# Eight-core macaron block: 128-row tiles and ten attention steps in place of 256-row halves and twelve, with every engine's program written out

## The edit

- Rows are worked in four tiles of 128. The front (first spectral stage, norms, projections) takes them as units of one, one and two tiles; everything behind attention goes tile by tile.
- Attention has ten steps: five groups of blocks, (0 to 3), (4 to 6), (7 to 9), (10 to 12), (13 to 15), each with both pairs of quads in turn.
- Each engine's program is a written-out list of calls in place of a loop with placed extras.
- The first tile's spectral matmul takes centred rows and the uncentred weights; VectorE squares its result. The angle reduction is shorter.
- All `fill` matmuls and all `keep_warm` behind the projections are gone; 22 `keep_warm` are left ahead of attention, of 51 in all before.
- The first tile's attention output is normalised on VectorE ahead of the maxima of step 8, but on TensorE `attn_T(0)` stands behind `score(8)` and `score(9)`, and the rest of that tile's output side behind it.

Shown are the steps' constants, the new helpers that copy and split, parts of the ScalarE and VectorE programs around attention's second half, the two hidden projections, the whole new TensorE program, and the calls of unread matmuls that it replaces.

```diff
-FILL = (5, 5, 3, 3, 3, 3, 3, 3, 3, 0, 3, 3)
-GROUPS = (((0, 1, 2, 3), (4, 5), (6, 7)), ((8, 9, 10), (11, 12, 13), (14, 15)))
-STEPS = tuple((hf, a, g) for hf in range(HALVES) for a in range(2) for g in range(3))
+UNITS = ((0, 1), (1, 2), (2, 4))
+GROUPS = ((0, 1, 2, 3), (4, 5, 6), (7, 8, 9), (10, 11, 12), (13, 14, 15))
+STEPS = tuple((g, a) for g in range(len(GROUPS)) for a in range(2))
+SLOT = (0, 4, 0, 4, 0)
+PIECES = (((0, 4, 0),), ((4, 3, 0), (0, 1, 3)), ((1, 2, 0), (4, 2, 2)), ((6, 1, 0), (0, 3, 1)))
+COMPLETE = (2, 6, 8, 10)
+POOL_NORMS, POOL_GATES, POOL_POWERS = 2, 2, 2
...
+            def o_copy(t):
+                act.wait_ge(pv_done, COMPLETE[t])
+                src = OUT_BANK.rearrange("p (a n) -> p a n", a=2)
+                for slot, n, to in PIECES[t]:
+                    ins = activation(o_sb[:, t, :, BQ * to:BQ * (to + n)], src[:, :, BQ * slot:BQ * (slot + n)], ACT.Copy)
+                ins.then_inc(o_out, 1)
...
+            def split_heads(k, c):
+                act.wait_ge(*((roped_dve[0], 1) if k == 0 else (roped_pool[0], k)))
+                lo, hi = UNITS[k]
+                src = rope[:, 0, cols(k)].rearrange("p (j n) -> p j n", n=BQ)
+                activation(q_heads[:, TJ * lo:TJ * hi, c, :], src, ACT.Copy, scale=qmask[:, c:c + 1]).then_inc(heads_act, 1)
+
+            def spread_values(n, c):
+                act.wait_ge(v_mm, (2, 3)[n])
+                src = V_BANK[n][:, 0:2 * P].rearrange("p (a d) -> p a d", d=HD)
+                dst = v_heads[:, 2 * TJ * n:2 * TJ * (n + 1)].rearrange("p j i (c e) -> p (j i) c e", c=4)
+                activation(dst[:, :, c, 0:HD], src, ACT.Copy, scale=vmask[:, c:c + 1]).then_inc(vbd_ready, 1)
...
+            split_heads(0, 0)
+            split_heads(0, 1)
+            split_heads(0, 2)
+            spread_values(0, 0)
+            spread_values(0, 1)
+            spread_values(0, 2)
+            spread_values(0, 3)
+            normedT(2)
+            split_heads(1, 0)
+            split_heads(1, 1)
+            split_heads(1, 2)
+            split_heads(1, 3)
+            exp(0, 0)
+            exp(0, 1)
+            exp(1, 0)
+            exp(1, 1)
+            split_heads(2, 0)
+            split_heads(2, 1)
+            split_heads(2, 2)
+            split_heads(2, 3)
+            exp(2, 0)
+            exp(2, 1)
+            exp(3, 0)
+            spread_values(1, 0)
+            exp(3, 1)
+            spread_values(1, 1)
+            o_copy(0)
+            spread_values(1, 2)
+            spread_values(1, 3)
+            exp(4, 0)
+            exp(4, 1)
+            exp(5, 0)
+            exp(5, 1)
+            exp(6, 0)
+            exp(6, 1)
+            exp(7, 0)
+            exp(7, 1)
+            attn_T(0)
+            o_copy(1)
+            exp(8, 0)
+            exp(8, 1)
+            h_ln(0)
+            h_exp(0)
...
+            def square():
+
+                dve.wait_ge(spec_mm[0], 1)
+                v.tensor_copy(spectrum[:], SPEC_BANK[0][:, 0:2 * P]).then_inc(sq_dve, 1)
+                dve.wait_ge(sq_dve, 1)
+                v.tensor_tensor(sq[:, 0, 0], spectrum[:], spectrum[:], ALU.mult).then_inc(sq_dve, 1)
...
+            normalise(0)
+            turn(6, 0)
+            maximum(8, 0)
+            maximum(8, 1)
+            turn(6, 1)
+            turn(7, 0)
+            residual(0)
+            turn(7, 1)
+            h_stats_(0)
             normalise(1)
+            maximum(9, 0)
+            maximum(9, 1)
+            turn(8, 0)
+            turn(8, 1)
+            clamp_up(0)
+            turn(9, 0)
+            residual(1)
+            weight_up(0)
+            turn(9, 1)
+            h_stats_(1)
+            normalise(2)
             sum_x2(0)
+            x2_stats_(0)
+            normalise(3)
             clamp_up(1)
             weight_up(1)
+            residual(2)
+            h_stats_(2)
+            residual(3)
+            h_stats_(3)
+            norm2(2)
+            x3_(0)
+            norm2(3)
...
+            def hidden(t):
+                pe.wait_ge(n2T_out, t + 1)
+                for c in range(CHUNKS):
+                    ins = mm(UP_BANK[t][:, c * P:(c + 1) * P], w1[:, c * P:(c + 1) * P], n2T[:, tile_cols(t)], start=True, stop=True)
+                ins.then_inc(up_mm, 1)
+
+            def hidden_gate(t):
+                for c in range(CHUNKS):
+                    ins = mm(GATE_BANK[t][:, c * P:(c + 1) * P], w3[:, c * P:(c + 1) * P], n2T[:, tile_cols(t)], start=True, stop=True)
+                ins.then_inc(gate_mm, 1)
...
+            keep_warm(6, OUT_BANK)
+            turned_x(0)
+            turned_x(1)
+            turned_x(2)
+            keep_warm(1, S3)
+            centred_x()
+            keep_warm(1, S3)
+            centred_weights()
+            spectral_first()
+            spectral(1)
+            spectral(2)
+            keep_warm(12, TURN_BANK)
             normedT(0)
+            keep_warm(2, TURN_BANK)
+            normedT(1)
             project(0, 0)
             project(0, 1)
             values(0)
+            values(1)
+            project(1, 0)
+            project(1, 1)
             score(0)
+            normedT(2)
             score(1)
+            project(2, 0)
+            shift(0, 0)
+            shift(0, 1)
+            shift(1, 0)
+            project(2, 1)
+            shift(1, 1)
+            score(2)
+            score(3)
+            shift(2, 0)
+            weigh(0)
+            shift(2, 1)
+            shift(3, 0)
+            values(2)
+            shift(3, 1)
+            score(4)
+            weigh(1)
+            score(5)
+            shift(4, 0)
+            shift(4, 1)
+            weighedT(0)
+            weigh(2)
+            score(6)
+            shift(5, 0)
+            shift(5, 1)
+            weigh(3)
+            score(7)
+            shift(6, 0)
+            shift(6, 1)
+            weigh(4)
+            shift(7, 0)
+            shift(7, 1)
+            score(8)
+            score(9)
+            attn_T(0)
+            weigh(5)
+            project_out(0)
+            shift(8, 0)
+            shift(8, 1)
+            weighedT(1)
+            weigh(6)
+            weigh(7)
+            shift(9, 0)
+            normed2T(0)
+            shift(9, 1)
+            attn_T(1)
+            hidden(0)
+            hidden_gate(0)
+            project_out(1)
+            weigh(8)
+            weighedT(2)
+            weigh(9)
+            project_down(0)
+            normed2T(1)
+            turned_x2(0)
             weighedT(3)
             hidden(1)
+            spectral_2(0)
+            hidden_gate(1)
+            attn_T(2)
+            attn_T(3)
+            project_out(2)
+            project_out(3)
+            normed2T(2)
             project_down(1)
+            hidden(2)
+            normed2T(3)
+            hidden_gate(2)
+            hidden(3)
+            hidden_gate(3)
+            turned_x2(1)
+            project_down(2)
+            spectral_2(1)
+            turned_x2(2)
+            project_down(3)
+            spectral_2(2)
+            turned_x2(3)
+            spectral_2(3)
...
-            keep_warm(4)
-            keep_warm(6)
-            keep_warm(16)
-            keep_warm(2)
-            keep_warm(7, TURN_BANK)
-            fill(4)
-                fill(FILL[u])
-            keep_warm(2, WARM_TAIL)
-            keep_warm(1, WARM_TAIL)
-            keep_warm(4, WARM_TAIL)
-            keep_warm(1, SCORE_BANK[3])
-            keep_warm(5, WARM_TAIL)
-            keep_warm(2, WARM_TAIL)
-            keep_warm(1, WARM_TAIL)
```

More of the change, by code:

```diff
@@ new lines, in build @@
+        up = sb("up", [P, TILES, PADDED])
+        sig = sb("sig", [P, TILES, PADDED])
+        weighted = sb("weighted", [P, TILES, PADDED])
+        gated = sb("gated", [P, TILES, PADDED])
+        x2 = sb("x2", T2)
+        x3 = sb("x3", T2)
+        ps = ctx.enter_context(nc.psum_tensor("ps", [P, 8, 512], FP32))
+        S0, S1, S2, S3, OUT_BANK, TURN_BANK, X, Y = (ps[:, i, :] for i in range(8))
+        SCORE_BANK = (S0, S1, S2, S3)
+        XT_BANK = (X, OUT_BANK, TURN_BANK)
+        XC_BANK = Y
@@ new lines, in build @@
+        MEAN_BANK = S0
+        SPEC_BANK = (S1, S2, S3)
+        YN_BANK = (X, X, Y)
+        PROJ_BANK = ((OUT_BANK, Y), (Y, Y), (Y, TURN_BANK))
+        V_BANK = (X, Y)
+        ATTN_BANK = (X, S0, X, S2)
+        WO_BANK = (Y, S1, Y, S3)
+        N2_BANK = (X, S0, X, S2)
+        UP_BANK = (Y, S1, Y, S3)
+        GATE_BANK = (X, S0, X, S2)
+        DOWN_BANK = (Y, S1, Y, S3)
+        X2T_BANK = (X, S0, X, S2)
+        SPEC2_BANK = (Y, S1, Y, S3)
+        x_in = tuple(sem(f"x_in_{k}") for k in range(len(UNITS)))
@@ L203, in corners @@
         def corners(bank, n):
-            whole = bank[:, 0:BQ]
-            return bass.AP(whole.tensor, whole.offset, [whole.ap[0], [WIN, n], [P, 2], [1, BQ]])
+            first = bank[:, 0:BQ]
+            return bass.AP(first.tensor, first.offset, [first.ap[0], [WIN, n], [P, 2], [1, BQ]])
         @block.sync
```

(292 more changed lines are left out.)

842 lines of the change are left out of this document (363 added, 479 removed).

## The program it belongs to

```python
def spectral(x):                       # called as _L0_ffn_ref
    real = x @ cos(theta + theta_noise)          # 128 x 128
    imag = x @ sin(phi + phi_noise)
    return sqrt(real * real + imag * imag)

x = x + 0.5 * spectral(layernorm(x))             # x is (8, 512, 128)
y = layernorm(x)
n1 = layernorm(y) * g1 + b1
q, k, v = n1 @ wq, n1 @ wk, n1 @ wv              # 16 heads of 8
q, k = rope(q), rope(k)
mask = (j <= i) & (i - j <= 128)                 # causal, window of 128
probs = softmax(where(mask, q @ k.T / sqrt(8), -inf))
h = y + (probs @ v) @ wo
n2 = layernorm(h) * g2 + b2
x = x + h + (silu(n2 @ w1) * (n2 @ w3)) @ w2     # hidden width 352
out = x + 0.5 * spectral(layernorm(x))
```

## Baseline

| what | value |
|---|---|
| time, median of 3 runs | 95.11 us (94.78 to 95.13) |
| the profiled execution | 95.16 us, slowest core's span 93.4 us |
| spans of the 8 cores | 90.1 to 93.4 us |
| TensorE busy | 76.3 us (82%) |
| VectorE busy | 52.5 us (56%) |
| ScalarE busy | 39.6 us (42%) |
| GpSimd busy | 14.2 us (15%) |

### Its profile

How to read it: one execution, slowest core, us unless ns; L and a number is a source line. 1 busy time by engine, 2 the same in 40 slices (tenths; PEclk the granted TensorE clock), 3 DMA queues, 4 the chain that set the end, 5 groups by cost and what they waited for, 6 DMA issues and landing times.

```text
span 93.4 us, 1988 instructions; the slowest of 8 cores (90.1 to 93.4 us)
## 1 busy us (share of the span) xinstructions
PE 76.3 (82%) x810; PEld 53.5 (57%) x810; DVE 52.5 (56%) x138; ACT 39.6 (42%) x95; POOL 14.2 (15%) x30
## 2 busy tenths in 40 slices
PE   1679896899979999999999699619997988949600
PEld 0135642656765878877788478408787764817300
DVE  0084546693997299566768471852360664684240
ACT  2218585740243166761343060351393157570540
POOL 6004130037000390000000000180008030000000
PEclk9999999999999999999999957997599999999995
DMA  0889300000000000000000000000000000001001
GB/s 2 256 191 296 143 0 0 0 11 0 0 0 0 7 0 0 7 4 0 7 0 0 0 0 7 0 0 0 0 0 7 0 0 0 0 19 37 0 0 56
DMA packets 1672, 2.45 MB, mean 26 GB/s; under 512 B 128, under 2 KB 1152, under 8 KB 1664
## 3 DMA queue, kind: packets, MB, share of 16 engines
q1 hardware_dynamic: 1376, 1.70, 6.2%
q10 hardware_dynamic: 288, 0.63, 2.6%
HBM read 2.07 MB, written 0.26 MB: 25 GB/s over the span
## 4 chain that ended last, share of the span: by engine, by line
PE 68%; ACT 12%; DVE 8%; DMA 5%; issue 2%; POOL 2%; DVEq 0%
PE ps L753 12%; PE ps L785 10%; PE ps L825 6%; PE ps L677 6%; PE ps L765 5%; DMA xt<-x 5%; PE ps L703 5%; PE ps L716 4%; PE ps L672 4%; PE ps L682 4%; PE ps L843 3%; ACT sig L298 3%; PE ps L799 2%; ACT mag L298 2%; PE ps L742 2%
## 5 line engine op out<-in xcount | busy, mean ns | idle before, releaser
L298 ACT ACTIVATE prob<-ps 128x320 f32<-128x320 f32 (+2 forms) x24 | 10.9, 505 | 18.3 <-PE ps L765 18.3
L677 PE MATMUL ps<-ident_b 128*128 128x512 bf16 x51 | 15.1, 429 | 1.9 <-POOL ident_b L232 1.9
L547 DVE TENSOR_REDUCE nmax<-ps 128x2 fp32r<-128x320 f32 (+2 forms) x24 | 12.6, 568 | 4.3 <-PE ps L753 4.1
L560 DVE STREAM_TRANSPOSE prob_T<-prob 128x320 f32<-128x320 f32 (+2 forms) x24 | 12.9, 576 | 2.3 <-ACT prob L298 2.2
L753 PE MATMUL ps<-k_rope,q_heads 32*128 32x160 f32 (+4 forms) x128 | 11.7, 309 | 0.0
L785 PEld LDWEIGHTS ps<-prob_T,v_heads 128*36 128x36 f32 x288 | 9.7, 120 | 2.8 <-issue 2.4
L785 PE MATMUL ps<-prob_T,v_heads 128*36 128x64 f32 (+3 forms) x288 | 11.0, 230 | 0.0
L753 PEld LDWEIGHTS ps<-k_rope,q_heads 32*128 32x128 f32 x128 | 8.9, 187 | 2.2 <-issue 1.7
L677 PEld LDWEIGHTS ps<-ident_b 128*128 128x128 bf16 x51 | 5.3, 107 | 7.0 <-POOL ident_b L232 1.9
L825 PE MATMUL ps<-n2T,late_sb 128*128 128x256 f32 x24 | 7.4, 472 | 1.1 <-ACT n2T L298 1.1
L765 PE MATMUL ps<-nmax,ident_r 128*128 128x320 f32 (+2 forms) x24 | 8.1, 419 | 0.0
(11 more groups left out here) (91 smaller groups left out, 99.9 us busy)
## 6 DMA issues: line engine op xcount, KB each, us to landing
late_sb<-late SPq DMA_DIRECT2D x1, 640.0 KB, 9.5
cos_sin<-tables SPq DMA_DIRECT2D x1, 512.0 KB, 8.4
qkv_sb<-qkv ACTq DMA_DIRECT2D x1, 358.0 KB, 7.0
raw<-angles ACTq DMA_DIRECT2D x1, 256.0 KB, 4.2
xt<-x SPq DMA_DIRECT2D x2, 128.0 KB, 5.8
out<-x SPq DMA_DIRECT2D x2, 128.0 KB, 1.8
```

The costliest lines, as they stand in the source:

```text
L298: return nc.scalar.activation(*a, **k)
L547: v.tensor_reduce(nmax[:, u, b, 0:n], SCORE_BANK[2 * (u % 2) + b][:, 0:n * cols].rearrange("p (j c) -> p j c", c=cols), AX, ALU.max, negat ...
L560: v.transpose(dst, src).then_inc(turned, 1)
L677: mm(bank.rearrange("p (b n) -> p b n", b=4), ident_b[:, :], ident_b[:].unsqueeze(1).to_broadcast([P, 4, P]), start=True, stop=True)
```

## Timing with the edit

The kernel now needs 14.9% less time.

The changed kernel takes 80.76 us (80.60 to 81.74, four runs) against 95.11 us; the ratio to the kernel before is 0.8513 with a 95% interval of 0.8397 to 0.8628. The profiled execution took 80.6 us, and its slowest core's span is 78.8 us against 93.4 us.

A forecast was written before the change was run, and what follows sets the result against it. TensorE's program order and unread matmuls were taken to bound the middle, dependences the end; 93.4 - 13.7 + 2.4 - 1 = 81.1 us of span, with 1.8 us between span and time 83 us, range 78 to 89.5.

The forecast's parts named there:

- the largest term: Attention: ten steps instead of twelve and no fills, estimated at 36 us, 13.7 us under the 49.70 us before.
- 6.0 us of fills: TensorE: all 41 unread fill matmuls removed, counted as 6.0 us of its time.
- 26 us of maxima and transposes: VectorE in attention: two maxima and two transposes a step, 2.6 us, so ten steps need 26 us.
- 5 us of other work: Attention on VectorE: rotations, normalising and residuals between the maxima and transposes, estimated at 5 us more.
- 5 us of start and drain: Attention: 5 us to start and drain, added to reach its 36 us.
- a smaller first unit: Front: the shorter first unit was to give about 1 us.
- the four pipelined tiles: End behind attention: shorter but more instructions, taken as 24.5 us instead of 22.10 us.
- a charge for more instructions and fixed order: End: more instructions and queues in fixed order add to it, within 24.5 us instead of 22.10 us.
- the first tile's late entry: End: late entry of the first tile adds to it, within the 24.5 us; no size of its own.
- The strongest slower case: TensorE: pauses without fillers halve its clock, 55 us of work stretch by some 15 us, about 97 us; slower 0.08.

## Review

### Why the prediction was right, and where its terms were off

**Main cause.** The kernel went from 95.11 us to 80.76 us because TensorE's stream through attention, from the first mask to the last value matmul, shrank from 49.7 us to 35.2 us: 10.3 us less busy time and 4.2 us less idle time. A core of the old kernel that ran without its fills (unread matmuls of 224 columns) and still kept the full clock needed 45.35 us there. So the fills, and the clock that the old order lost in spite of them, stand for 4.4 us of the 14.5 us, and the new order with smaller tiles and fewer steps for the other 10.1 us. The prediction gave attention 36 us and the whole 83 us (78 to 89.5), faster with a chance of 0.9. Direction and range held, and so did the size of the largest term, but not the working behind it.

**The removed unread matmuls alone are not the gain; the new order is what makes them dispensable.** The prediction counted 6.0 us of fills as removed and saw the danger in the clock. Taking the fills out of the old kernel made it slower, 98.44 us (ratio 1.032): on its slowest core the granted clock was 0.59 for 23.5 us of attention, that is the lower of the two levels, 1.2 GHz, for most of it. The changed kernel has no fills either; TensorE pauses for 0.17 us in its attention, and all eight cores were granted 1.00 there. The old order with its fills lost clock too: its TensorE waited 2.05 us for GpSimd's norm, and the granted clock was 0.87 over the last 13.5 us of attention. Moving the first half's FFN a step later, which took that wait away, went with mean clocks of 0.979 to 0.995 on the eight cores of the profiled execution, against 0.952 to 0.969 before. The Trainium skill, "TensorE: Matmul & The Clock Gate", section "What's actually happening", says that the clock is gated by how busy TensorE has been of late, and its section "Loop structure matters more than you think" that the loop nest decides whether matmuls stay at the full clock. These traces agree in part. The dense order kept the clock on all eight cores; the old order without fills lost it on six and kept it on two, with the same program and first pauses of 0.95 us on one that lost it and 0.96 us on one that kept it. So that the short idle time is what keeps the clock is likely, but not shown by itself.

**How much is order.** That core of the old kernel without fills was busy for 38.9 us and idle for 6.5 us of its 45.35 us. The changed kernel, with no fills and the same clock, needs 35.2 us. Of these 10.1 us, 6.3 us are waits: for GpSimd's norm of a 256-row half (2.4 us at once), for exps (2.3 us), for the normalised attention (0.9 us) and for ScalarE's copy of the normed rows (0.7 us). The other 3.8 us are work. With twelve steps in place of ten the changed kernel took 83.25 us, 2.5 us more, and TensorE's work in attention grew by 1.7 us, yet it was idle for only 0.8 us; so the number of steps is a price of its own, and most of the waits left with tiles and written-out order. The remaining 2.1 us of work are for the most part FFN projections, one tile's in place of a half's (1.7 us against 3.0 us at full clock). In the old kernel, moving only the first-half FFN one step later gave 93.12 us, ratio 0.979, about 2 us. The runs don't part the size of the tiles from the order of the calls, and the split rests on single cores of different executions.

**The step that failed in kind: the path through attention was named for the wrong engine.** The prediction first said that TensorE bounds attention, then built its 36 us from VectorE: 26 us of maxima and transposes, 5 us of other work, 5 us of start and drain. VectorE was indeed busy for 29.3 us, near 26 + 5, but it has 5.9 us of slack in 35.2 us, and TensorE, busy for 35.06 us, has almost none. Thirty unread matmuls put back into the changed kernel raised TensorE's busy time by 2.7 us and attention by the same 2.7 us; the time was 83.14 us. That 36 us came out so near was luck: VectorE's load and a guess of 5 us for start and drain happened to add up to TensorE's load, which the prediction did not add up.

**The front was mis-sized.** The prediction took 1 us off for a smaller first unit; attention started 0.6 us later. The third unit of x (128 KB) took 7.3 us to land and came at 9.0 us on the slowest core, and the sine of the spectral weights stood behind that unit's copy in ScalarE's queue until 10.0 us, with its angles ready at 5.5 us. With that unit's transposes, copy and statistics moved behind the first unit's work the kernel took 78.43 us, 2.3 us less, all of it in the front (19.99 us instead of 22.17 us).

**The end was mis-sized.** The prediction gave the four pipelined tiles 24.5 us; they took 21.4 us, where the old end took 22.1 us with fewer tiles' worth of work in it. It had added a charge for more instructions and fixed order. ScalarE's busy time did rise, from 9.36 to 13.73 us, but only about 5 us of it stand in the chain that ended last, where the old end had about 6 us; TensorE is busy for 14.38 of 21.40 us. Sixteen wide unread matmuls, 4.6 us of TensorE's 14.09 us in the old end, left it too, and no run shows what that gave or cost. That the first tile's late entry costs anything wasn't borne out: with its transpose and output projection ahead of the last scores the kernel took 81.64 us, not less than 80.76 us. What each part of the end is worth was not tried.

**The errors partly cancelled.** Against the predicted span of 81.1 us the measured one is 78.8 us: attention 0.8 us and the end 3.1 us shorter than forecast, the front 1.6 us longer.

**The strongest slower case** (without fillers TensorE pauses, its clock falls towards half, 97 us) did not happen in the changed kernel's attention. It did in a small way behind it: after TensorE had waited 1.28 us for a norm on VectorE, the slowest core's clock was at the lower level for about 3.5 us, and six FFN matmuls took 1.49 us in place of 0.87 us. The old order without its fills shows the case in full, 98.44 us. That this is near 97 us says nothing for the price: the prediction put the slower clock and its stalls at some 15 us, while the slowest core of that kernel lasted 8.4 us longer than the one that kept the clock (96.0 against 87.6 us).

### What to carry to other kernels

Unread matmuls can cover for waits in an order: remove the waits first, then try the kernel without the fillers. Here the fillers' removal alone cost 3.2%. Once an engine's stream is dense, each instruction on it counts in full, so fewer and larger steps can pay, here 2.5 us for two of twelve. In programs written out by hand, look for a call that waits for a late load ahead of one whose inputs are ready; three such calls cost 2.3 us here.

### What the hardware showed that was not expected

- TensorE was busy for 21.98 of 23.53 us (93%) in the old kernel without fills and still was granted 0.59 of its clock there. The clock fell behind a pause of 0.95 us, and TensorE's share of busy time is high after that because each matmul takes longer at the lower clock. A core of the same execution paused for 0.96 and 0.72 us at the same places and kept the clock; why is open.
- The eight cores of that one execution, with the same program, had mean clocks from 0.878 to 0.981 and spans from 96.0 down to 87.6 us. Since the slowest core is the metric, such an order is paid for at its worst core's clock.
- A fill of 224 columns cost the path 0.09 us in the changed kernel (2.7 us for 30, in bursts of six), where the old kernel's chain showed 0.39 us for a burst of three.
